# A fused vision-text block on one core: thresholds by DMA and VectorE, the scatter inside the batch loop, unrolled expert passes

**Profile.** The page is one execution under the profiler, slowest core; times in us unless marked ns, Lnnn a source line. Parts: engine busy times, 40 slices in busy tenths (PEclk is TensorE's granted clock), DMA queues, the critical chain, the costliest instruction groups (busy, mean ns, idle before and its releaser), DMA issues. The chain is left out here.

```text
span 5734.0 us, 114280 instructions
## 1 busy us (share of the span) xinstructions
PE 5071.7 (88%) x44079; PEld 3099.1 (54%) x44079; DVE 3159.0 (55%) x9310; ACT 3824.9 (67%) x6225; POOL 1198.3 (21%) x989
## 2 busy tenths in 40 slices
PE   5798999999999999999999999999999999976076
PEld 2355565646565555656564656555565656552044
DVE  4556574757565665656475756566565647320233
ACT  1215868687785968686868778595858686868022
POOL 2212213040312131220304031213122030300500
PEclk8579999999999999999999999999999999987588
DMA  2000000000000000000000000000000000010401
GB/s 86 16 16 16 16 6 30 5 16 18 18 16 20 16 20 16 20 16 6 31 5 16 18 18 16 20 16 20 16 20 16 6 31 5 2 34 1 108 20 47
DMA packets 69876, 120.97 MB, mean 21 GB/s; under 512 B 10959, under 2 KB 55867, under 8 KB 62907
## 3 DMA queue, kind: packets, MB, share of 16 engines
q1 hardware_dynamic: 66235, 109.02, 5.8%
q0 software_dynamic: 3072, 4.27, 0.3%
HBM read 62.16 MB, written 17.01 MB: 14 GB/s over the span
## 5 line engine op out<-in xcount | busy, mean ns | idle before, releaser
L1260 ACT ACTIVATE arena<-K,Q 128x518 f32<-128x518 f32 x4160 | 2683.4, 719 | 334.8 <-PE ps L1142 212.2
L1142 PE MATMUL ps<-arena,wasel 128*32 128x259 f32 x16640 | 1162.0, 402 | 83.2 <-ACT arena L1260 76.6
L1436 DVE BATCH_NORM_STATS2 tally<-arena 104x6 f32<-104x259 f32 x2560 | 918.9, 417 | 492.4 <-ACT arena L1207 491.8
L1207 ACT ACTIVATE arena<-ps,ntau 104x518 f32<-104x518 f32 x1280 | 816.5, 690 | 463.0 <-PE ps L901 376.9
L811 POOL TENSOR_TENSOR arena<-arena 104x518 f32<-104x518 f32 x640 | 739.7, 1177 | 1343.8 <-DVE arena L1544 1342.1
L1142 PEld LDWEIGHTS ps<-arena,wasel 128*32 128x32 f32 x16640 | 468.4, 112 | 664.2 <-issue 244.8
L901 PE MATMUL ps<-arena 64*104 64x259 f32 x5120 | 752.7, 412 | 83.6 <-ACT arena L1207 49.2
L1544 DVE TENSOR_SCALAR arena<-ps 104x518 f32<-104x518 f32 x640 | 416.3, 692 | 537.4 <-PE ps L1046 533.6
L901 PEld LDWEIGHTS ps<-arena 64*104 64x104 f32 x5120 | 423.7, 172 | 381.1 <-issue 255.3
L796 POOL TENSOR_TENSOR rstd<-vare,neg_half 104x5 f32<-104x5 f32 x64 | 75.1, 1173 | 2456.8 <-DVE vare L1353 2456.8
L1118 PE MATMUL ps<-w,arena 128*104 128x128 f32 x5120 | 581.7, 273 | 0.0
(11 more groups left out here) (261 smaller groups left out, 4485.0 us busy)
## 6 DMA issues: line engine op xcount, KB each, us to landing
xb<-in_x SPq DMA_DIRECT2D x17, 2048.0 KB, 7.8
arena<-arena SPq DMA_DIRECT2D x32, 1040.0 KB, 5.8
xb<-x_sorted SPq DMA_DIRECT2D x72, 64.0 KB, 1.8
x_rows<-xn SPq DMA_DIRECT2D x16, 260.0 KB
arena<-x_rows SPq DMA_DIRECT2D x1, 4160.0 KB
w<-in_L_ffn_W SPq DMA_DIRECT2D x2, 2048.0 KB, 8.5
w<-in_L_ffn_W SPq DMA_DIRECT2D x16, 256.0 KB, 6.9
out<-arena SPq DMA_DIRECT2D x1, 4096.0 KB, 16.0
```

The costliest lines, as they stand in the source:

```text
L1142: last = mm(ps[LOGITS][32 * g:32 * g + 32, c, 0:HALF], wasel[:, m, :], th[:, n % TH_RING, N * g + HALF * c:N * g + HALF * c + HALF], start ...
L1207: A(halves(R[:, n % RING_R, :]), P(key)[0:TW, :, 0:HALF], ACT.Relu, bias=ntau[:, hd, t:t + 1]).then_inc(READ(key), 1)
L1260: made = A(th[:, n % TH_RING, N * g:N * g + N], K2[:, 0:N], ACT.Tanh, bias=Q2[:, i:i + 1])
L1436: last = V.bn_stats(tally[:, hh, t, c, :], R[:, slot, HALF * c:HALF * c + HALF])
```

**Starting point.**

| | us |
|---|---|
| time, median of 3 runs | 5711.81 (5700.87 to 5711.87) |
| the profiled execution, its own time | 5735.75 |
| its span | 5734.0 |
| TensorE busy | 5071.7 (88%) |
| ScalarE busy | 3824.9 (67%) |
| VectorE busy | 3159.0 (55%) |
| GpSimd busy | 1198.3 (21%) |

**Computes.**

```python
def entmax15(z):                       # attention weights, over the keys
    z = z / 2.0
    z = z - max(z)
    ...                                # tau_star: the threshold of each query
    return square(maximum(z - tau_star, 0.0))

h = concatenate([tok(x, vc_dict, W1, b1, W2, b2), txt])      # 518 rows of 128 a batch
h = h + entmax_attn(layernorm(h), w_qkv, w_out)              # 8 heads of 64
h = h + moe_top2(layernorm(h), Wr, br, W1, b1, W2, b2)       # 8 experts, 512 hidden
h = h + tanh_attn(layernorm(h), Wx, Wt, bt, Wa, ba)          # tanh over 518 x 518 pairs x 64
xf = layernorm(h).reshape(-1, 128)                           # 16 * 518 rows
routes, pmax = argmax(softmax(xf @ Wg + bg)), max(softmax(xf @ Wg + bg))
xs = xf * pmax
out_tok = relu(xs @ V1[routes] + c1[routes]) @ V2[routes] + c2[routes]
h = h + out_tok[argsort(routes)].reshape(h.shape)            # sorted over all batches
```

**Modification.** The thresholds go to DRAM (`tau_rows`) and come back spread over all partitions (`tau_all`), one pair of heads at a time; VectorE adds them to the scores while it empties PSUM, and GpSimd makes relu and then square. Each batch scatters its own rows at the end of its `back` stage, into a bin for each expert (`x_bins`) whose fill level is kept on the chip. The passes are one straight run of 72 items: the first layer comes out transposed, from weights that ScalarE copies, and its bias moves into the relu (max against -c1) and into c2. Estimates and priorities of the static order change too.

```diff
-XT_RING = 3
+XT_RING = 4
+STORE = 8
...
-                step(m, PE, 1.68, "st", u, takes=[(key, 2) for key in keys])
-                step(m, DVE, 0.61, "relu", u, 0, ...)
-                step(m, POOL, 1.1, "square", u, 0, after=[(DVE, "relu", u, 0)])
+                step(m, PE, 0.87, "st", u, takes=[(key, 2) for key in keys])
+                step(m, DVE, 0.63, "shift", u, 0, ...)
+                step(m, POOL, 2.2, "square", u, 0, after=[(DVE, "shift", u, 0)])
...
-PRIORITY = {("mid", "pe"): -150, ("mid", "dve"): 225, ("front", "pe"): 100, ("front", "act"): 200, ("back", "pe"): 50, ("values", "pe"): -150,
-            "st": 300, "weigh": -250, "o": 275, "v1": 175, "tanh": -250, "sums": -75}
+PRIORITY = {("mid", "pe"): -150, ("front", "pe"): 100, ("back", "pe"): 250, ("values", "pe"): -175, "st": 300, "weigh": 200,
+            "o": 175, "oT": 300, "q": 100, "same shape": -150, "square": -50, ("next", "pe"): 200, "y": -125, "k": -125,
+            "newton": -300, "turn": -300, ("back", "act"): -250, "tok": -100, "quad": -200, ("front", "dve"): -75}
...
+                    def tau_out():
+                        wait_read(sp, "taus")
+                        for hh in range(2):
+                            for c in range(2):
+                                r = 32 * (2 * hh + c)
+                                sp.dma_start(tau_rows[:, hh, HALF * c:HALF * c + HALF], tauB[r:r + PAIRS, :]).then_inc(tau_written, 16)
+                    def tau_in_(p):
...
+                        sp.dma_start(tau_all[:, p % 2].rearrange("q h n -> q (h n)"),
+                                     tau_rows[p:p + 1].rearrange("o h n -> o (h n)").broadcast_to([TW, 2 * N])).then_inc(tau_in[p % 2], 16)
...
                     def square(u, hh):
                         wait_read(pool, ("st", u, hh))
                         r = RW[:, (2 * u + hh) % RING_W, :]
+                        g.tensor_scalar(r, r, 0.0, None, ALU.max).then_inc(relu_done, 1)
+                        pool.wait_ge(relu_done, 2 * u + hh + 1)
                         g.tensor_tensor(r, r, r, ALU.mult).then_inc(square_done, 1)
...
+                    def scatter():
+                        pool.wait_ge(place_ready, 1)
+                        pool.wait_ge(xs_ready, 1)
+                        for t in range(NT):
+                            w = TW if t < NT - 1 else LAST
+                            g.indirect_dma_start(out=x_bins, out_offset=bass.IndirectOffsetOnAxis(ap=place_u[0:w, t:t + 1], axis=0),
+                                                 in_=xn[0][0:w, t, 0:D], in_offset=None).then_inc(scattered, 16)
...
-                                mm(P(keys[hh])[0:TW, c, 0:HALF], kpB[DH * hh:DH * hh + DH, p, TW * jt:TW * jt + TW],
-                                   qpB[DH * hh:DH * hh + DH, p, HALF * c:HALF * c + HALF], start=True, stop=False)
-                        for c in range(2):
-                            for hh in range(2):
-                                r = 32 * (2 * hh + c)
-                                last = mm(P(keys[hh])[0:TW, c, 0:HALF], selp[r:r + PAIRS, p, :], tauB[r:r + PAIRS, :], start=False, stop=True)
+                                last = mm(P(keys[hh])[0:TW, c, 0:HALF], kpB[DH * hh:DH * hh + DH, p, TW * jt:TW * jt + TW],
+                                          qpB[DH * hh:DH * hh + DH, p, HALF * c:HALF * c + HALF], start=True, stop=True)
...
-                        V.tensor_scalar(halves(RW[:, (2 * u + hh) % RING_W, :]), P(key)[0:TW, :, 0:HALF], 0.0, None, ALU.max).then_inc(READ(key), 1)
+                        dve.wait_ge(tau_in[p % 2], 16 * (p // 2) + 16)
...
+                        V.tensor_tensor(halves(RW[:, (2 * u + hh) % RING_W, :]), P(key)[0:TW, :, 0:HALF], halves(tau_all[:, p % 2, hh, :]),
+                                        ALU.add).then_inc(READ(key), 1)
...
+                    def places():          # rank of each row in its bin, from two matmuls on OH
...
+                        V.tensor_copy(place_u[:], place_f[:]).then_inc(place_ready, 1)
...
-                for n in range(B * NT):
-                    w = TW if n % NT < NT - 1 else LAST
-                    g.indirect_dma_start(out=x_sorted, ...).then_inc(scattered, 16)
-                pool.wait_ge(scattered, 16 * B * NT)
...
+                for e in range(E):
+                    end = sp.value_load(end_tab[0:1, e:e + 1], min_val=0, max_val=E * BIN - ROWS)
+                    sp.dma_start(x_bins[bass.ds(end, ROWS), :], ones[:]).then_inc(pads_written, 16)
...
-        with nc.Fori(0, PASSES) as q:
-            with nc.Block() as block:
+        with nc.Block() as passes:
...
-                        mm(ps[0][:, i % 2, :], xtT[:, i % 2, :], w1f[:, bass.ds(e * (FC * 128), FC * 128)],
-                           start=True, stop=True).then_inc(up_full, 1)
-                    def turn_up(i):
...
-                            last = tr(ps[1][:, i % 2, ROWS * c:ROWS * c + ROWS], up_b[:, i % 2, 128 * c:128 * c + 128], ident[:])
+                    for c in range(FC):
+                        last = mm(ps[0][:, i % 2, ROWS * c:ROWS * c + ROWS], w1_now[:, i % 2, 128 * c:128 * c + 128], xtT[:, i % 2, :],
+                                  start=True, stop=True)
...
+                        A(w1_now[:, i % 2, :], w1f[:, bass.ds(e * (FC * 128), FC * 128)], ACT.Copy).then_inc(w1_ready, 1)
...
+                        V.tensor_tensor(upT[:, i % 2], ps[0][:, i % 2, :].rearrange("p (c n) -> p c n", c=FC),
+                                        minus_c1[:, bass.ds(e * FC, FC)].unsqueeze(2).broadcast_to([128, FC, ROWS]), ALU.max).then_inc(upT_ready, 1)
```

More of the change, by code:

```diff
@@ L167, in work @@
         step(f, DVE, 0.6, "flag", after=[(PE, "check")], ends=["residue"])
-        step(f, "all", 4.0, "more", after=[(DVE, "flag")], takes=[("more", 2)], ends=["more"])
-        step(f, PE, 1.6, "taus", after=[("all", "more"), (PE, "st", 4 * NT - 1)], takes=[("taus", 1)])
-        step(f, ACT_, 1.5, "taus", after=[(PE, "taus"), (PE, "st", 4 * NT - 1)], ends=["taus"])
+        step(f, "all", 2.0, "more", after=[(DVE, "flag")], takes=[("more", 2)], ends=["more"])
+        step(f, PE, 1.6, "taus", after=[("all", "more")], takes=[("taus", 1)])
+        step(f, ACT_, 1.5, "taus", after=[(PE, "taus")], ends=["taus"])
+        step("taus", SP, 1.6, "tau_out", after=[(ACT_, "taus")], lag=2.5)
         step("values", SP, 0.3, "qk_copy", after=[(PE, "st", 4 * NT - 1), (ACT_, "k", PAIRS - 1), (DVE, "q", PAIRS - 1)], lag=9.0)
@@ L188, in work @@
         units = PAIRS * NT
+        for p in range(PAIRS):
+            step("tau_in", SP, 0.4, "tau_in", p, after=[(DVE, "shift", (p - 1) * NT - 1, hh) for hh in range(2)] if p > 1 else (), lag=4.5)
         for u in range(units + 1):
@@ L439, in fusion_kernel @@
         ex = sb("ex", [128, T])
-        OH = sb("OH", [TW, B * NT, E])
+        OH = sb("OH", [TW, NT, E])
+        fill = sb("fill", [128, E])
+        bin_row = sb("bin_row", [128, E])
+        ahead = sb("ahead", [128, NT, E])
+        place_f = sb("place_f", [TW, NT])
+        place_u = sb("place_u", [TW, NT], U32)
+        c1T = sb("c1T", [128, E, FC])
+        minus_c1 = sb("minus_c1", [128, E * FC])
         tidx8 = sb("tidx8", [SW, 4, 8], U32)
@@ L488, in fusion_kernel @@
         xnT.append(cut(BACK + 4 * N * TH_RING, D, T))
[L490 to L495, removed]
+        c2_s, y_sum = cut(0, ROWS, E, D), cut(E * D, ROWS, SORTED, D)
+        at = E * D + SORTED * D
+        over, gt, part, own = [cut(at + E * a, 128, E, n) for a, n in ((0, SORTED), (SORTED, PP), (SORTED + PP, PP), (SORTED + 2 * PP, PP))]
+        w1_now = cut(at + E * (SORTED + 3 * PP), 128, 2, FC * 128)
         xt = xb[:, 0:XT_RING * D].rearrange("p (a c) -> p a c", a=XT_RING)
         xtT, y_row = [xb[:, (XT_RING + i) * D:(XT_RING + i + 2) * D].rearrange("p (a c) -> p a c", a=2) for i in (0, 2)]
[L498 to L505, removed]
+        upT = xb[:, (XT_RING + 4) * D:(XT_RING + 4 + 2 * FC) * D].rearrange("p (a c n) -> p a c n", a=2, c=FC)
+        tables = xb[:, (XT_RING + 4 + 2 * FC) * D:]
+        tile_no = tables[:, 0:SORTED]
+        pair_no, pair_e, pair_t, pair_lo, pair_hi, pair_at, mask, real = [tables[:, SORTED + PP * i:SORTED + PP * i + PP] for i in range(8)]
+        assert SORTED + 8 * PP <= RES * RES - (XT_RING + 4 + 2 * FC) * D
         total = sb("total", [128, E])
@@ L513, in fusion_kernel @@
         shift = sb("shift", [128, E])
-        over = cut(at + SORTED * D + B * NT * D, 128, E, SORTED)
+        turned_sum = sb("turned_sum", [128, E])
         row_no = sb("row_no", [128, 1])
[L516 to L522, removed]
+        e_tab = sb("e_tab", [1, PP], I32)
+        t_tab = sb("t_tab", [1, PP], I32)
+        at_tab = sb("at_tab", [1, PP], I32)
+        end_tab = sb("end_tab", [1, E], I32)
         ps = [ctx.enter_context(nc.psum_tensor(f"ps{i}", [128, 2, 512], F32)) for i in range(4)]
@@ L773, in _ @@
                         sp.wait_ge(qk_in, 32)
-                    if back and not mid:
```

(147 more changed lines are left out.)

272 lines of the change are left out of this document (91 added, 181 removed).

**After the run.** New time over old: 0.9964, so close to no change.

The changed kernel takes 5691.25 us (median of 8 runs, 5681.44 to 5694.96) against 5711.84 us: a ratio of 0.9964, 95% interval 0.9952 to 0.9975. That is 20.6 us faster, where 382 us had been forecast. Its profiled execution took 5681.44 us with a span of 5679.6 us. That of the kernel before lies 24 us above its median, so parts read from the two traces do not add up exactly to the difference of the medians.

A forecast was written before the change was run, and what follows sets the result against it. It took TensorE to bound the loop (285 of 300 us busy), with a stretch behind it where GpSimd issues scatters and TensorE idles. Sum: 5712 - 215 - 110 - 55 = 5332 us; predicted 5330 us, range 5240 to 5430.

The forecast's parts named there:

- 215 in the loop over the batches: Loop over batches: 244.2 us of TensorE work goes, less 30 us for waits and the new order, about -215 us.
- 110 in placing the rows: Behind the loop: scatters move under TensorE's work, prefix chain shrinks, against a drain and eight pad writes; about -110 us.
- 55 in the expert passes: Expert passes: hidden-tile transposes go, 43 us, and three of four pass starts, some 10 us more; about -55 us.
- the threshold matmuls cost TensorE 244 us: Loop: the threshold matmuls that go take 244.2 us of TensorE in all, 15.3 us for each of 16 batches.
- the loop is TensorE's: Loop over batches: TensorE is busy 285 of 300 us, so the time there is TensorE's work.
- GpSimd's second instruction stays off the path and costs 30 us: Attention: GpSimd at 2.3 us a half unit, some 125 of 285 us, off the path; 30 us allowed for waits and order.
- The rival that it named, GpSimd fighting VectorE for memory: Attention: GpSimd's two instructions take 6 us each half unit, 320 against 300 us a batch, about 5827 us; slower: chance 0.04.
- the order could take it up: Loop: waits before the weighing and the new static order together take 30 us off the gain.
- moving the scatter under the loop is free: Behind the loop: the scatters, some 105 us of issue, move under TensorE's work; five more a batch on GpSimd, off the path.
- the 43 us that the four transposes of the hidden tile were to bring: Passes: the four transposes, 0.60 of an item's 2.79 us, go; 72 x 0.6 = 43 us.
- 10 us had been counted: Passes: three of four pass starts with their barriers go, some 10 us.

**Why the prediction was wrong.**

The forecast gain was 382 us: 215 in the loop over the batches, 110 in placing the rows and 55 in the expert passes. Measured were 20.6. The main cause is the max that the change adds on GpSimd: it took back 200 us.

**That the threshold matmuls cost TensorE 244 us and that the loop is TensorE's: right in kind, too high in size.** With VectorE's addition in place of the matmuls and the square alone on GpSimd the kernel took 5490.9 us; with the matmuls back, and nothing else changed but the relu that goes with them and the transport of the thresholds, 5632.5 us. So their removal is worth 142 us, not 244. TensorE's work in a batch went from 298.2 to 286.9 us, 11.3 us rather than the 15.3 us that the busy time of their group gave, and idle time took back 2.3 us of that. The busy times of groups overlap: with the matmuls back they add up to 315.9 us a batch where TensorE as a whole was busy for 298.2, so a group's own busy time overstates what goes with it.

**That GpSimd's second instruction stays off the path and costs 30 us: this is the step that failed, and the main cause of the outcome.** The max on GpSimd costs 200 us: leaving it out, with the same order on every engine, took the kernel from 5691.3 to 5490.9 us. The two instructions were sized at 2.3 us a half unit (a head on one tile of 104 keys) from the square's 1.18 us. The max took 1.58 us, and both together 2.69 us, 108 us a batch. GpSimd was then judged by its share of the whole batch, some 125 of 285 us, which looks idle. But the attention of a batch does not have the whole batch: it is a chain of 40 half units, scores, shift, max, square, weighing, with room for two units (four half units) at a time, and behind it come the output projection and eight experts. Attention took 133.7 us, GpSimd was busy for 121.9 of them, and the weighing matmuls on TensorE waited for it 11.9 us a batch, against 3.5 us without the max. TensorE stood idle for 30.4 us a batch instead of 19.4. With the max on VectorE, where it took 0.63 us, the kernel took 5541.3 us, 50 us more than with the square alone: the same second step costs a quarter as much there, so it is the engine that counts. As it was made, the exchange of matmuls for GpSimd work lost 59 us: 5691.3 us against 5632.5 us with the matmuls back.

**The rival that it named, GpSimd fighting VectorE for memory, is not the main cause.** By it GpSimd's two instructions would take 6 us for each half unit. Such stretched instructions were there (4.30 and 3.81 us at the start of a batch), but few: the means of the max and the square, 1.58 and 1.11 us, lie only 0.14 us together over their medians, 1.50 and 1.05 us. With the square alone its mean lay 0.15 us over its median too (1.20 and 1.05 us). The weighing matmuls' wait at the start of a batch, where these instructions stand, was 5.8 us with the max and 3.5 without; the other waits of the batch, 6.1 us, were gone without it. So the fight is a small part of the 200 us.

**That the order could take it up.** The prediction had put the new order's waits into the same 30 us. Neither of the two other orders that were run helped: with the estimate of GpSimd's part raised to the measured 2.7 us the kernel took 5760.7 us, with the priorities of before 5766.7 us.

**That moving the scatter under the loop is free: not so.** With the thresholds on TensorE as before, and only the scatter, its places and the passes changed, a batch took 315.1 us in the old priorities and 315.4 us in the new ones, against 310.7 us: some 4.5 x 16 = 72 us, an estimate from one profiled execution of each. The prediction had no term for it. Whether the scatter's own work or the order around it costs this was left open; in the new order the root of a norm on GpSimd stood 1.8 us a batch behind the scatter's five issues.

**That the stretch behind the loop falls by 110 us for placing and by 55 us in the passes: right in size, and wrong in one cause.** It fell by 114 us (168.3 to 54.1) and by 50 us (264.7 to 214.7). But the 43 us that the four transposes of the hidden tile were to bring did not come: items followed each other every 2.74 us before and every 2.75 us after (medians). The step took an item's time to be TensorE's; but in the last pass before, and in 57 of 70 steps from item to item after, the chain that ended last goes through VectorE's three instructions and its register loads, some 2.75 us an item, and not through TensorE. This is read from the traces; no run changed VectorE's part. What the passes gained is their starts: three of them stood 19.3 to 19.4 us apart from the last item, 50 us over the normal pace, where 10 us had been counted. The right sum came from two errors that cancel, which is luck.

By the medians: the scatter, the passes and the new order brought 79 us (5711.8 to 5632.5) where 165 had been forecast, the removal of the matmuls 142 us more (to 5490.9) where 244 had been, and the max on GpSimd took 200 us back (to 5691.3) where 30 had been. The three terms fell short by 86, 102 and 170 us, together 358 of the 361 us that are missing.

**What to carry to other kernels.**

Judge an engine that gets more work by the stretch of the chain in which that work stands, not by its share of the whole loop: GpSimd was busy for 135 of the 317 us of a batch, and for 122 of the 134 us of attention, where TensorE waited for it. Before a term is taken from an engine's busy time in a repeated item, look whether that engine is in the chain from item to item: in the passes it was VectorE, and less work for TensorE brought nothing. Take the duration of a new instruction from a row of the same operation on the same engine; where there is none, as for the max on GpSimd, the size of the term is unknown and belongs in the range. When TensorE's work moves to a slower engine, one more run with the added instruction left out tells the price of the move from the worth of the work that went.

**What was unexpected of the hardware.**

On GpSimd a max of a tile with a constant took longer than a product of two operands: 1.50 us (the median of 640 on 104 x 518 float32) against 1.05 us. The Trainium skill, GPSIMD Engine Reference, section 4.1 (Engine selection), has one-input operations there at roughly line rate and two-input ones about twice as slow as on VectorE. This case shows the one-input operation as the slower of the two, at 1.59 us against VectorE's 0.63 us, and the measurement decides.

At the start of a batch the same two instructions took 4.30 and 3.81 us. In each of these VectorE ran one product of the tokenizer, with two tiles of on-chip memory as its inputs; the timeline of VectorE in the kernel after:

```profile
2754.01 2.75 DVE L1362 TENSOR_TENSOR arena<-arena,xb 128x1764 f32<-128x1764 f32 x1
...
2758.47 2.65 DVE L1362 TENSOR_TENSOR arena<-arena,xb 128x1764 f32<-128x1764 f32 x1
```

1.50 + 2.75 = 4.25 us and 1.05 + 2.65 = 3.70 us: GpSimd's instruction is longer by about the whole of VectorE's. The Trainium skill, SBUF — State Buffer, section "Who interferes with whom", says that a VectorE instruction with two inputs in SBUF contends with a GpSimd instruction that reads SBUF, and that the port pair that they share is an exclusive lock; the trace agrees with both. Both times GpSimd's record, which is rough, begins first, by 0.16 and 0.24 us, and it is still GpSimd that is held up. TensorE stood still for 5.80 us at that place, the longest of its waits for GpSimd in the batch, until the second half unit had been squared. The two instructions took 2.80 and 2.76 us more than their medians, so by this estimate nearly all of that wait would not be there without the two products.
